# Attention and mixture-of-experts layer on 8 cores: residual rows loaded during the last expert tile, four gather buffers

### Which function is being tuned?

```python
x = _layernorm(x + attn(x, W_Q, W_K, W_V, W_O))
# the expert part
probs = softmax(einsum('bsd,ed->bse', rmsnorm(x), router_weight))
topk_w, topk_idx = top_k(probs, 2)               # weights normalised to sum 1
for e in range(8):                               # HID = 2816
    gate, up = split(einsum('bsd,hd->bsh', normed, gate_up_weight[e]))
    moe_out += combine[..., e] * einsum('bsh,dh->bsd', silu(gate) * up, down_weight[e])
x = _layernorm(x + clip(alpha) * moe_out)        # x: (4, 4096, 1024) float32
```

### What does the change do?

Every residual tile has a buffer of its own (16 buffers on the place of `gd0` to `gd5`), and SyncE issues their loads in the loop over expert tiles, at the last tile, each three of them after TensorE's down matmuls have finished with the weight buffer that they overwrite. `y1` and `y2` are rings of four, on the place of `gd6`, `gd7` and `gd10`. The SyncE program after the expert tiles holds only the stores to `out`.

```diff
@@ -253,12 +253,16 @@
     xrow = [place(f"xrow{i}", [128, D], BF16) for i in range(4)]
     assert cur[0] <= oL
 
-    y1 = [place_at(f"y1_{i}", [128, D], F32, oG + 4096 * i) for i in range(3)]
-    y2 = [place_at(f"y2_{i}", [128, D], F32, oG + 4096 * (3 + i)) for i in range(3)]
-    xr = [place_at(f"xr{i}", [128, D], F32, oG + 4096 * (6 + i)) for i in range(3)]
-    zb = [place_at(f"zb{i}", [128, D], F32, oG + 4096 * (9 + i)) for i in range(3)]
-    sqd = place_at("sqd", [128, D], F32, oG + 4096 * 12)
-    outsb = [place_at(f"outsb{i}", [128, D], F32, oG + 4096 * (13 + i)) for i in range(2)]
+    def after(k, i):
+        return oG + 12288 * k + 4096 * i
+
+    xr = [place_at(f"xr{i}", [128, D], F32, after(i // 3, i % 3)) for i in range(NT)]
+    NY = 4
+    y1 = [place_at(f"y1_{i}", [128, D], F32, after(6 + i // 2, i % 2)) for i in range(NY)]
+    y2 = [place_at(f"y2_{i}", [128, D], F32, after(6 + i // 2, 2) if i % 2 == 0 else after(10, i // 2)) for i in range(NY)]
+    zb = [place_at(f"zb{i}", [128, D], F32, after(8, i)) for i in range(3)]
+    sqd = place_at("sqd", [128, D], F32, after(9, 0))
+    outsb = [place_at(f"outsb{i}", [128, D], F32, after(9, 1 + i)) for i in range(2)]
 
     sc = [nc.alloc_psum_tensor(f"sc{i}", [128, 1024], F32).ap() for i in range(2)]
     pa = [nc.alloc_psum_tensor(f"pa{i}", [128, 1024], F32).ap() for i in range(2)]
@@ -298,9 +302,9 @@
     l_row = [sem(f"l_row{i}") for i in range(4)]
     l_gd = [sem(f"l_gd{i}") for i in range(HC // 2)]
     l_ys = [sem(f"l_ys{i}") for i in range(NEV)]
-    l_y1 = [sem(f"l_y1_{i}") for i in range(3)]
-    l_y2 = [sem(f"l_y2_{i}") for i in range(3)]
-    l_xr = [sem(f"l_xr{i}") for i in range(3)]
+    l_y1 = [sem(f"l_y1_{i}") for i in range(4)]
+    l_y2 = [sem(f"l_y2_{i}") for i in range(4)]
+    l_xr = sem("l_xr")
     l_out = [sem(f"l_out{i}") for i in range(2)]
 
     p_u1 = sem("p_u1")
@@ -949,13 +953,14 @@
 
         for tt in range(NT):
             k = tt % 3
-            e.wait_ge(l_xr[k], 16 * (tt // 3 + 1))
-            e.wait_ge(l_y1[k], 16 * (tt // 3 + 1))
+            if tt == 0:
+                e.wait_ge(l_xr, 16 * NT)
+            e.wait_ge(l_y1[tt % NY], 16 * (tt // NY + 1))
             if tt >= 3:
                 e.wait_ge(a_out, tt - 2)
-            step(e.scalar_tensor_tensor(zb[k][:, :], y1[k][:, :], cw1[:, tt:tt + 1], xr[k][:, :], ALU.mult, ALU.add))
-            e.wait_ge(l_y2[k], 16 * (tt // 3 + 1))
-            step(e.scalar_tensor_tensor(zb[k][:, :], y2[k][:, :], cw2[:, tt:tt + 1], zb[k][:, :], ALU.mult, ALU.add,
+            step(e.scalar_tensor_tensor(zb[k][:, :], y1[tt % NY][:, :], cw1[:, tt:tt + 1], xr[tt][:, :], ALU.mult, ALU.add))
+            e.wait_ge(l_y2[tt % NY], 16 * (tt // NY + 1))
+            step(e.scalar_tensor_tensor(zb[k][:, :], y2[tt % NY][:, :], cw2[:, tt:tt + 1], zb[k][:, :], ALU.mult, ALU.add,
                                         accum_out=rs[5][:, k:k + 1]))
             e.engine_nop().then_inc(v_z, 1)
             e.tensor_scalar(rs[0][:, 2 * k:2 * k + 1], rs[5][:, k:k + 1], -1.0 / D, None, ALU.mult).then_inc(v_mean, 1)
@@ -1060,12 +1065,12 @@
         for k in range(NEV):
             e.wait_ge(l_ys[k], 16 * len(range(k, ROWS0[-1], NEV)))
         for tt in range(NT):
-            if tt >= 3:
-                e.wait_ge(v_z, tt - 2)
-            e.indirect_dma_start(out=y1[tt % 3][:, :], out_offset=None, in_=ys,
-                                 in_offset=bass.IndirectOffsetOnAxis(ap=pos1[:, tt:tt + 1], axis=0)).then_inc(l_y1[tt % 3], 16)
-            e.indirect_dma_start(out=y2[tt % 3][:, :], out_offset=None, in_=ys,
-                                 in_offset=bass.IndirectOffsetOnAxis(ap=pos2[:, tt:tt + 1], axis=0)).then_inc(l_y2[tt % 3], 16)
+            if tt >= NY:
+                e.wait_ge(v_z, tt - NY + 1)
+            e.indirect_dma_start(out=y1[tt % NY][:, :], out_offset=None, in_=ys,
+                                 in_offset=bass.IndirectOffsetOnAxis(ap=pos1[:, tt:tt + 1], axis=0)).then_inc(l_y1[tt % NY], 16)
+            e.indirect_dma_start(out=y2[tt % NY][:, :], out_offset=None, in_=ys,
+                                 in_offset=bass.IndirectOffsetOnAxis(ap=pos2[:, tt:tt + 1], axis=0)).then_inc(l_y2[tt % NY], 16)
 
     def sync_program(e):
         e.dma_start(out=cs[:, :], in_=cst[:, :]).then_inc(l_cst, 16)
@@ -1106,22 +1111,20 @@
         for i, (base, n) in enumerate(TILES):
             if i + 2 < len(TILES):
                 load_rows(i + 2)
+            if i == NTL - 1:
+                for tt in range(NT):
+                    if tt % 3 == 0:
+                        e.wait_ge(p_d, HC * i + 2 * (tt // 3) + 2)
+                    e.dma_start(out=xr[tt][:, :], in_=xres[tt * 128:(tt + 1) * 128, :]).then_inc(l_xr, 16)
             for tq in range(n // 128):
                 r = ROWS0[i] + tq
                 e.wait_ge(v_ev, 2 * (r + 1))
                 e.dma_start(out=ys[base + tq * 128:base + (tq + 1) * 128, :], in_=ev[r % NEV][:, :]).then_inc(l_ys[r % NEV], 16)
 
 
-        e.wait_ge(p_u, HC * len(TILES))
-        for tt in range(NT + 2):
-            if tt < NT:
-                if tt >= 3:
-                    e.wait_ge(v_z, tt - 2)
-                e.dma_start(out=xr[tt % 3][:, :], in_=xres[tt * 128:(tt + 1) * 128, :]).then_inc(l_xr[tt % 3], 16)
-            if tt >= 2:
-                o = tt - 2
-                e.wait_ge(a_out, o + 1)
-                e.dma_start(out=out[o * 128:(o + 1) * 128, :], in_=outsb[o % 2][:, :]).then_inc(l_out[o % 2], 16)
+        for tt in range(NT):
+            e.wait_ge(a_out, tt + 1)
+            e.dma_start(out=out[tt * 128:(tt + 1) * 128, :], in_=outsb[tt % 2][:, :]).then_inc(l_out[tt % 2], 16)
         e.wait_ge(l_out[0], 16 * 8)
         e.wait_ge(l_out[1], 16 * 8)
 
```

### What did one profiled run look like?

How to read it: one execution, slowest core, us unless ns; L and a number is a source line. 1 busy time by engine, 2 the same in 40 slices (tenths; PEclk the granted TensorE clock), 3 DMA queues, 4 the chain that set the end, 5 groups by cost and what they waited for, 6 DMA issues and landing times.

```text
span 2506.6 us, 43528 instructions; the slowest of 8 cores (2497.0 to 2506.6 us)
## 1 busy us (share of the span) xinstructions
PE 2130.2 (85%) x15230; PEld 1286.7 (51%) x15230; DVE 715.7 (29%) x1610; ACT 907.8 (36%) x1374; POOL 453.9 (18%) x490
## 2 busy tenths in 40 slices
PE   6898989989898989860689999999999999999900
PEld 4343423333333224440467777777777777777600
DVE  4332333333232344451122222222222222222233
ACT  0467667676767776510111111111111111111133
POOL 2020111111110200005222121212222121221031
PEclk9899999999999889865799999999999999999955
DMA  9743524161515442214958859395785939578197
GB/s 153 197 65 45 74 39 79 26 84 35 72 26 72 77 101 73 71 43 147 200 112 165 170 103 205 67 199 118 154 170 107 207 68 197 125 145 168 36 286 248
DMA packets 91005, 296.32 MB, mean 118 GB/s; under 512 B 30384, under 2 KB 50864, under 8 KB 76848
## 3 DMA queue, kind: packets, MB, share of 16 engines
q0 software_dynamic: 49504, 218.38, 47.0%
q1 hardware_dynamic: 41296, 75.16, 9.1%
HBM read 841.20 MB, written 93.59 MB: 373 GB/s over the span
## 4 chain that ended last, share of the span: by engine, by line
PE 75%; ACT 7%; issue 6%; DMA 5%; DVE 4%; POOL 1%; another core or an unknown queue 0%; ACTq 0%; DVEq 0%; SPq 0%; POOLq 0%
PE sc L522 14%; PE sc L525 14%; PE pa L537 10%; PE pa L388 8%; PE pa L466 8%; PE sc L446 6%; PE pa L398 5%; ACT pt L597 4%; PE sc L537 4%; DMA xr<-xres 3%; PE pa L433 2%; DMA gd<-wgd,wdix 2%; POOL xs L1052 1%; PE pa L423 1%; PE pa L406 1%
## 5 line engine op out<-in xcount | busy, mean ns | idle before, releaser
L597 ACT ACTIVATE pt<-sc,bnd 128x1024 bf16<-128x1024 f32 (+1 forms) x576 | 588.2, 1065 | 266.0 <-PE sc L446 260.9
L621 ACT ACTIVATE sil<-sc 128x256 f32<-128x256 f32 (+1 forms) x506 | 177.9, 352 | 986.8 <-PE sc L525 986.2
L522 PE MATMUL sc<-xt,gd 128*128 128x256 bf16 (+1 forms) x4048 | 462.5, 257 | 29.5 <-DMA gd<-wgd,wdix 29.2
L525 PE MATMUL sc<-xt,gd 128*128 128x256 bf16 (+1 forms) x4048 | 462.1, 257 | 0.0
L934 DVE TENSOR_TENSOR hid<-sil,sc 128x256 bf16<-128x256 f32 (+1 forms) x506 | 191.7, 380 | 891.4 <-ACT sil L621 747.9
L522 PEld LDWEIGHTS sc<-xt,gd 128*128 128x128 bf16 x4048 | 357.6, 98 | 166.2 <-issue 34.8
L525 PEld LDWEIGHTS sc<-xt,gd 128*128 128x128 bf16 x4048 | 352.4, 98 | 33.6
L466 PE MATMUL pa<-pt,vv 128*128 128x512 bf16 (+3 forms) x1280 | 351.2, 366 | 7.9 <-DVE pt L754 3.8
L537 PE MATMUL pa<-gd,hid 128*128 128x512 bf16 x1210 | 344.4, 380 | 0.0
L1044 POOL DMA_INDIRECT gd<-wgd,wdix x184 | 183.9, 1000 | 646.6 <-PE pa L537 617.3
L446 PE MATMUL sc<-qT,kT 64*128 64x512 bf16 (+3 forms) x1280 | 230.6, 372 | 81.3 <-ACT pt L597 76.7
(11 more groups left out here) (174 smaller groups left out, 1117.2 us busy)
## 6 DMA issues: line engine op xcount, KB each, us to landing
wgdb<-wgd POOLq DMA_DIRECT2D x48, 768.0 KB, 8.3
ys<-ev SPq DMA_DIRECT2D x39, 512.0 KB, 4.3
xs<-zt SPq DMA_DIRECT2D x1, 9984.0 KB, 46.6
xrow<-xs SPq DMA_DIRECT2D x39, 256.0 KB, 5.4
xsb<-xw POOLq DMA_DIRECT2D x8, 1024.0 KB, 36.2
xot<-xo SPq DMA_DIRECT2D x16, 512.0 KB, 3.7
xres<-xh SPq DMA_DIRECT2D x16, 512.0 KB, 2.7
xr<-xres SPq DMA_DIRECT2D x16, 512.0 KB, 9.4
```

The lines of the kernel that those rows point to most:

```text
L522: e.matmul(o[:, 0:n], gu[hc // 2][:, w0 + dc * 128:w0 + (dc + 1) * 128], x[:, dc * n:(dc + 1) * n], start=(dc == 0), stop=(dc == 7))
L525: m = e.matmul(o[:, 256:256 + n], gu[hc // 2][:, w0 + D + dc * 128:w0 + D + (dc + 1) * 128], x[:, dc * n:(dc + 1) * n], start=(dc == 0), s ...
L597: e.activation(pt[n % 3].rearrange("p (h q) -> p h q", h=2)[:, :, 0:w], sc[n % 2].rearrange("p (h q) -> p h q", h=2)[:, :, 0:w], AF.Exp, s ...
L621: e.activation(sil[g % NSIL][:, 0:nn], pb[g % 3][:, 0:nn], AF.Silu).then_inc(a_sil, 1)
```

### How long did it take before?

| | |
|---|---|
| time, 3 runs | 2504.5, 2732.78, 2736.57 us |
| the profiled execution | 2508.17 us, span 2506.6 us on core 2 |
| spans of the 8 cores in it | 2497.0 to 2506.6 us |
| last matmul of the experts ends | about 2375 us |
| last stage (gather, add, normalise, store) | about 2383 us to the end |
| PE / ACT / DVE busy over the span | 85% / 36% / 29% |
| chain that ended last, share of `xr<-xres` | 3% of the span, 35.3% of the stretch from 2330 us on |

### Did it help?

New time over old: 0.9892, so faster.

| | before | after |
|---|---|---|
| runs, us | 2504.5, 2506.7 | 2477.49, 2478.45, 2479.05, 2479.34 |
| ratio | | 0.9892, 95% interval 0.9868 to 0.9916 |
| spans of the 8 cores in the profiled execution, us | 2497.0 to 2506.6 | 2462.7 to 2477.5 |
| last stage, mean of 8 cores, us | 125.1 | 95.1 |

The profiled execution of before took 2508.17 us, that of after 2479.05 us. The kernel became 1.1% faster, 27 us (0.0108 of 2505).

What follows compares the result with a forecast made beforehand. The prediction took the stretch after the last expert tile, with DMA engines 92 to 93% busy, as the bound. Gathers and stores at 91 us in place of 112, perhaps 1 us more: 2504.5 less 22 is 2482 us, range 2468 to 2498.

Steps and rivals of the forecast that it cites:

- the term of 22 us: Stretch after the last expert tile: the whole forecast saving, taken from 2504.5 us to give 2482 us.
- I count bytes, not waits.: After the last expert tile: a late residual load reflects DMA engines 92 to 93% busy, so bytes leaving set the saving.
- 19 to 24 us: At the end: 13 residual loads, 6.8 MB, leave; 24 us at 286 GB/s, 19 us at 359 GB/s, 21 at share 0.92.
- May give 1 us more: Beside the last store to ys (4.04 us): the first three residual loads leaving may save 1 us more.
- 91 us in place of 112.: At the end: gathers (61 us) and stores (23 us) stay, 84 us of engine time, 91 us at share 0.92, against 112.
- No cost beside the last expert tile.: Last expert tile: 8.4 MB at 290 GB/s need 29 us of about 57 us and land before it ends; cost nothing.
- The way to a slower kernel: TensorE's end: 16 loads still landing delay the last store to ys some 30 us; time then about 2515 us.
- The fourth gather buffer adds nothing.: Gather rings: the fourth buffer only keeps the DMA queue filled and adds nothing of its own.

### Why the forecast had the direction right and the cause wrong

The main cause: the last stage (from the last store to `ys` to the end, mean of the 8 cores) became 30.1 us shorter because two prices fell together, each shown by putting it back alone. 13 residual loads of together 6.8 MB that neither VectorE nor ScalarE waits for, put back into the last stage, made it 15.5 us longer. The old order (load, VectorE, ScalarE, store, next load) put back with loads of only 0.4 MB, VectorE waiting for each, made it 12.6 us longer. Together that is 28.1 of the 30.1 us. In ratios to before, 0.0059 and 0.0046, together 0.0105 of 0.0108; each of these differences is uncertain by about 0.003, 7 us, so the split rests on the traces, where the 8 cores of a kernel spread over 3 to 10 us and no core of either put-back kernel (105.3 to 111.9 us) comes near those of before (122.7 to 128.4) or after (89.8 to 99.3). The remaining 2 us are not explained; the first three residual loads, 1.6 MB, which also left the stage and were put back in no kernel, may account for them.

Laid out as mean length of the last stage, one profiled execution of each:

| | residual loads not waited for there | one load a tile in the old order, waited for |
|---|---|---|
| full loads in the last stage | 110.6 us (6.8 MB) | 125.1 us (before, 8.4 MB) |
| not in it | 95.1 us (after) | 107.7 us (0.4 MB) |

The three other than before have four gather buffers; the fourth buffer given to the kernel before changed nothing (ratio 1.0004).

The same four stages, divided into the time that the 16 DMA engines were busy (the queues' shares in the DMA view of each core over its own last stage, times its length) and the rest, mean of 8 cores:

| | length, us | DMA engines busy, us | idle, us |
|---|---|---|---|
| before | 125.1 | 106.6 | 18.5 |
| after | 95.1 | 79.2 | 15.8 |
| 6.8 MB put back, not waited for | 110.6 | 99.0 | 11.6 |
| order put back with 0.4 MB | 107.7 | 80.5 | 27.3 |

The bytes cost busy time and fill some that was idle; the order costs almost only idle time. With both gone the idle time is nearly what it was, as the changed kernel has idle time of another kind: its engines are 0.97 busy up to 2440 us and 0.67 after it.

Point by point:

- **The time.** 2482 us was forecast with a range of 2468 to 2498, by taking 22 us from 2504.5; 2478.75 us was measured. The interval of the ratio allows 21 to 33 us, so the term of 22 us was not far off as a number. It was one term where there are two, and that 22 came as near as it did was partly luck: too high a price for the first stood in for a part of the second, which was left out.
- **"I count bytes, not waits." This step failed.** It read a DMA share of 0.92 as a full stage, gave the whole saving to the bytes and put the waits for late loads at nothing. The old order put back with hardly any bytes cost 12.6 us: the engines' idle time rose from 15.8 to 27.3 us. With 6.8 MB back and VectorE not waiting for them the share up to 2440 us was 0.99 in the mean of the cores, against 0.90 before, and the stage was 14.5 us shorter than before; that difference holds the 1.6 MB of the first three loads besides the order.
- **The bytes were sized too high.** 19 to 24 us was forecast for 6.8 MB; put back they cost 15.5 us (17.9 us in a kernel with four output buffers in place of two). Their engine time was sized well: put back, the engines were busy 19.8 us longer. But their idle time fell in the same step, from 15.8 to 11.6 us, so that the stage grew by less. Where the bytes leave, the stage does not stay full: after 2440 us the changed kernel's DMA share is 0.67, and the chain ends in ScalarE's normalisation of tiles already gathered. Why the idle time is there is argued from that chain and was not tested alone. The two errors, no price for the order and too high a price for the bytes, cancelled in part (28.1 us by the two put-back kernels against 22).
- **"May give 1 us more", for the first three residual loads.** They are 1.6 MB, and most of it is in the 16.5 MB from which the forecast took its rate (16 stores and 13 loads are 15.2 MB). At the 19.8 us of engine time that 6.8 MB took, an estimate is 4.6 us of engine time. What they cost the stage is not shown, as no kernel put them back.
- **"91 us in place of 112."** This was the stretch that the queues' engine time fills at a share of 0.92: 84 us for gathers and stores after the change, 103 us with the 13 loads before it. The engine time that stayed was nearly right, 79.2 us. The share was not: over the whole last stage it was 0.85 before and 0.83 after, and in the changed kernel, core 6, 0.97 up to 2440 us and then 0.67.
- **No cost beside the last expert tile.** Right, as far as it can be read. TensorE was busy 64.00 of 64 us with a DMA share of 0.44 beside it, and the last stage starts at 2377.5 us against 2377.0; in five other kernels with these early loads it started at 2374.9 to 2379.9 us.
- **The way to a slower kernel**, loads that still land when TensorE ends and hold up the last store to `ys`: did not happen. The last was issued at 2356.5 us and took at most 7.7 us; the store took 2.70 us.
- **The fourth gather buffer adds nothing.** Right, shown on both sides: 0.9875 with three in the changed kernel against 0.9892 with four, intervals overlapping, and 1.0004 in the kernel before.

### What carries over to other kernels?

A DMA share of 0.92 next to an engine that waits 55 us for loads is two findings, not one, and the second needs a price of its own. The bytes can be priced by the engines' busy time. The share that is missing does not give the order's price: over the whole stage it was 0.15 before and 0.17 after, and yet the order, put back alone, cost 12.6 us. Loads whose data is ready long before belong beside a stage that uses little DMA (here a share of 0.05), and if they can't go there, issue them so that nobody waits for them: with 6.8 MB in the stage and no engine waiting for it, it was still 14.5 us shorter than before. To split such a gain, put the bytes back without a reader, and a small load with its reader; together the two made up 28.1 of the 30.1 us.

### What did the runs show of the hardware?

In this stage a load's latency was mostly that of the traffic around it. A transfer of 32 KB took 11.48 and 9.46 us beside the gathers and 2.43 us after them; the full loads of 512 KB had taken 10.0 us in the median at the same place. This agrees with what the Trainium skill's page "DMA: Bandwidth & Descriptors" says under "Issuing engines are not separate DMA queues": transfers started by different engines run on the same 16 DMA engines and interleave.

With all 8 cores in the stage the highest rate of a core from 2400 to 2440 or from 2440 to 2480 us was 335 GB/s, at a DMA share of 0.97 (the changed kernel, core 0), from gathered rows and direct transfers mixed; with the 6.8 MB put back one core reached 332 GB/s at 0.99. The same page's section "Bandwidth" states roughly 358 GB/s for each of two cores that stream from one HBM domain at once; the trace stays 6% below that, and no run here shows whether HBM or the DMA engines set the 335.
